# Pattern numbers packed in pairs for the sign stage: half the words read by TensorE, two numbers taken out of each by register arithmetic

### What is the reference?

```python
gate = sigmoid(einsum('hbi,ei->hbe', xh, proj_w) + proj_b)
gate = (gate > 0.5)                       # 8 bits per token: 256 possible patterns
w = einsum('hbe,heio->hbio', gate, weight)
y = einsum('hbi,hbio->hbo', sign(xh), sign(w))
y = y * scale
...
x = x + _L1_ffn_ref(_layernorm(x, axis=-1), ...)
```

### What was edited?

VectorE packs `block_pat` into `pat2` at the start of the stage: each word is 256 times the second number of a pair plus the first. TensorE waits for that once, reads 8 words per step where it read 16, and takes the two numbers out of each with an AND and a shift in registers. All else stays.

```diff
         BANKS = 4
+        pat2, b_pk = sb("pat2", [1, NB * PT // 2], I32), sem("patterns_paired")
...
                 pe.sem_inc(b_y, CREDIT)
+                pe.wait_ge(b_pk, 1)
 
                 def apply(q, r):
                     t = group(q, r)
-                    pats = load_indices(nc, block_pat[0:1, bass.ds(t * BG, BG)], PAT)
+                    two = load_indices(nc, pat2[0:1, bass.ds(t * (BG // 2), BG // 2)], PAT * PAT)
+                    pats = [v for w in two for v in (w & (PAT - 1), (w >> E1).with_bounds(min_val=0, max_val=PAT - 1))]
                     wait_loaded(pe, b_in[r], q)
...
                 v = nc.vector
                 dve.sem_inc(e_o, CREDIT)
+                twos = block_pat[:, :].rearrange("o (k c) -> o k c", c=2)
+                v.scalar_tensor_tensor(pat2[:, :], twos[:, :, 1], float(PAT), twos[:, :, 0], ALU.mult, ALU.add).then_inc(b_pk, 1)
                 link = Links(dve, e_l, 1)
```

### Where does the old version spend its time?

The page is one execution under the profiler, slowest core; times in us unless marked ns, Lnnn a source line. Parts: engine busy times, 40 slices in busy tenths (PEclk is TensorE's granted clock), DMA queues, the critical chain, the costliest instruction groups (busy, mean ns, idle before and its releaser), DMA issues. The chain is left out here.

```text
span 1535.7 us, 34109 instructions
## 1 busy us (share of the span) xinstructions
PE 1097.1 (71%) x7597; PEld 915.4 (60%) x7598; DVE 918.0 (60%) x4087; ACT 815.0 (53%) x2068; POOL 881.5 (57%) x962
## 2 busy tenths in 40 slices
PE   2777887784198988899999974999999972553100
PEld 1566676664077776787888863777778762543100
DVE  3588677784276665667777764789888760002222
ACT  0777676772044544565555533788878731553200
POOL 1357565667175666405555566767777471037776
PEclk9788889995599999999999996999999955555555
DMA  5333333321467666655555414544433103779744
GB/s 193 116 97 90 105 111 111 104 94 60 115 176 194 185 184 179 182 167 162 167 167 170 140 57 139 169 132 134 134 108 101 52 31 71 135 158 202 183 125 118
DMA packets 232340, 204.32 MB, mean 133 GB/s; under 512 B 93348, under 2 KB 174248, under 8 KB 231976
## 3 DMA queue, kind: packets, MB, share of 16 engines
q1 hardware_dynamic: 173576, 144.45, 33.4%
q0 software_dynamic: 25088, 44.09, 9.7%
q10 hardware_dynamic: 33568, 14.68, 4.1%
HBM read 89.74 MB, written 104.99 MB: 127 GB/s over the span
## 5 line engine op out<-in xcount | busy, mean ns | idle before, releaser
L942 POOL DMA_INDIRECT y_d<-yo,y_row x144 | 137.9, 957 | 139.8 <-DVE y_row L1101 70.0
L1687 POOL DMA_INDIRECT ye<-yb_d,slot x128 | 127.8, 998 | 125.4 <-DMA yb_d<-yb_s 86.7
L1008 PEld LDWEIGHTS bank<-w_s,hidT 128*128 128x128 f32 x1152 | 147.5, 191 | 63.9 <-issue 54.8
L1008 PE MATMUL bank<-w_s,hidT 128*128 x1152 | 155.8, 278 | 37.6 <-issue 33.8
L926 POOL DMA_INDIRECT xe_d<-x1s,ix x128 | 127.7, 998 | 57.2 <-issue 29.8
L1304 POOL DMA_INDIRECT sorted_d<-sx,slot x128 | 124.7, 974 | 60.9 <-issue 34.2
L1039 ACT ACTIVATE gate<-bank 128x256 f32<-128x256 f32 x288 | 94.8, 381 | 120.3 <-PE bank L988 95.0
L1082 DVE COPY hidT<-bank 128x512 f32<-128x512 f32 x144 | 99.5, 691 | 90.1 <-PE bank L997 85.5
L1752 DVE TENSOR_TENSOR oe<-ye,rows_b 128x512 f32<-128x512 bf16 x32 | 22.3, 696 | 218.7 <-DMA ye<-yb_d,slot 218.7
L1297 POOL DMA_INDIRECT yg<-y_d,slot x128 | 125.5, 981 | 45.6 <-issue 36.0
L479 POOL DMA_INDIRECT xe_d<-xn,ix x128 | 127.2, 994 | 39.2 <-issue 37.0
(11 more groups left out here) (257 smaller groups left out, 3033.2 us busy)
## 6 DMA issues: line engine op xcount, KB each, us to landing
xg<-xe_d SPq DMA_DIRECT2D x288, 66.0 KB
y_d<-yo SPq DMA_DIRECT2D x72, 128.0 KB
sorted_d<-zeros SPq DMA_DIRECT2D x32, 288.0 KB
xa<-in_xt_dram SPq DMA_DIRECT2D x32, 256.0 KB
xd<-in_xt_dram SPq DMA_DIRECT2D x32, 256.0 KB
x_d<-xo SPq DMA_DIRECT2D x32, 256.0 KB
x1s<-x_d SPq DMA_DIRECT2D x32, 256.0 KB
sgn_d<-sg SPq DMA_DIRECT2D x32, 256.0 KB
```

The source lines that it names most:

```text
L942: pool.indirect_dma_start(y2_d, bass.IndirectOffsetOnAxis(ap=y_row[:, r, k:k + 1], axis=0), yo[:, r, k, :], None).then_inc(y2_sc[r], 16)
L1008: last = mm(by[:, k * P:(k + 1) * P], hidT[:, r % 4, k, c * P:(c + 1) * P], w3_s[:, bass.ds(experts[k], 1), c, :].rearrange("p a c -> p (a ...
L1687: pool.indirect_dma_start(ye[:, t % 8, j, :], None, yb_d, bass.IndirectOffsetOnAxis(ap=slot1[:, t * G + j:t * G + j + 1], axis=0)).then_in ...
```

### How long did it take before?

| what | before |
|---|---|
| median of 3 runs | 1529.62 us (1528.5 to 1532.3) |
| profiled execution, its own time | 1537.5 us |
| span of the profiled execution | 1535.7 us |
| mean granted TensorE clock | 0.834 |
| TensorE busy | 1097.1 us (71%) |
| VectorE busy | 918.0 us (60%) |
| ScalarE busy | 815.0 us (53%) |
| GpSimd busy | 881.5 us (57%) |

### What happened to the run time?

The edit hardly moved the run time (+0.47%).

The change makes the kernel slower: 1538.86 us (median of 19 runs) against 1532.36 us before, measured on the same chips in 19 runs. The ratio is 1.0047, with a 95% interval of 1.0037 to 1.0057, or about 7.2 us (5.7 to 8.7 by the interval).

The account below looks back on a forecast made before the run. It took TensorE's 17 steps up to the store, then GpSimd's gathers, to bound the kernel. At most 0.65 us saved less 0.4 us returned, net about 0.2 us a step times 17, 3.4 us less: 1526.3 us, range 1518 to 1533.5.

Parts of the forecast that it names:

- Where the time is paid: TensorE's first 17 steps, 66.8 us up to the store releasing GpSimd, then GpSimd's gathers at about 1.3 us each.
- What the smaller load gives: Gap between TensorE's steps, taken for sixteen register loads: eight fewer, at most 80 ns each, save at most 0.65 us a step.
- What the extraction costs: Sixteen added register operations per TensorE step, an AND or shift per product, about 25 ns each: 0.4 us goes back.
- The slower case: TensorE's sequencer limits throughout, added operations cost some 60 ns each, step grows 0.35 us: 1535.5 us; slower 0.16.
- The packing on VectorE: One VectorE operation before the first product, which waits for its transposed load: well under a microsecond.

### Why was the prediction wrong?

The kernel became slower by 0.47% (1538.86 us against 1532.36) because the AND that takes the first number out of each packed word is an instruction of its own on TensorE's sequencer, ahead of a product that waits on that sequencer. With that AND alone put into the kernel before (16 words read, as ever) the kernel took 1542.36 us, 1.0059 (1.0038 to 1.0081) times before. With the AND replaced by a remainder, which is built into the address instruction that stands there anyway, the changed kernel was level with before: 1.0000 (0.9981 to 1.0019).

**That the sequencer sets the pace.** In the kernel before the products come about 125 ns apart, and TensorE's weight loads have records of 125 to 129 ns, so the weight loads could set that pace too. Against it stands that a small growth of the address instruction shows in full. With half the words read and nothing taken out of them, its records are mostly 51 and 55 ns long where they were 46, and the products come 129 and 133 ns apart (medians) where they came 124.

**Where the time is paid: right.** The prediction said that TensorE's steps count only until the store of step 16, 17 steps, and that GpSimd's gathers at 1.3 us each set the rest. After the change that stretch is 6.72 us longer in the trace (66.80 to 73.52 us from first product to store), the gathers go at the same rate, and the kernel lost about 7.2 us (5.7 to 8.7 by the interval). With the AND alone the stretch grew by 9.0 us and the kernel by 9.0 us, with the shift alone by 3.1 and 2.6 us.

**What the smaller load gives: right in what it pays for, the size only in part.** The prediction took the gap between steps for the register load, not for ScalarE as the trace's releaser had it, at no more than 80 ns a word, and eight words fewer for at most 0.65 us a step. The load fills the gap but for 0.23 us of 1.64, and its minimum fell from 1.10 to 0.59 us, 64 ns a word. With the load halved and nothing taken out of the words, the gap fell by 0.40 us, the step by 0.29 us, and the kernel took 0.9981 (0.9966 to 0.9995) times before, about 2.9 us less. In the changed kernel the mean gap fell by 0.66 us, from 1.64 to 0.98 us. That this agrees with 0.65 is in part luck: there the transfer engines were less busy (a share of 0.71, against 0.79 before and 0.85 with the load halved alone), and the load was shorter with them.

**What the extraction costs: wrong, and this term turned the sign.** The prediction put sixteen added operations at about 25 ns each, 0.4 us a step; no trace or run showed the 25 ns. The products became 1.02 us longer, which 16 operations at 64 ns would give. They are not alike. The shift became a division inside the address instruction and costs 38 ns (shift alone in the kernel before: products 2.30 to 2.61 us a step). The AND stands alone and costs 99 ns (AND alone: 2.30 to 3.00 us, with seven of the eight ANDs between products; the eighth is in the gap). A step so has 0.66 us less of gap and 1.02 us more of products: 0.36 us more, 5.7 us over the 16 starts and another 1.0 us up to the store of the last.

**A smaller part is the base.** The forecast of 1526.3 us was counted from 1529.62 us, the median of 3 runs before; 19 runs gave 1532.36. Of the 12.6 us between forecast and result 2.7 us are this.

**The slower case was told, and given too little weight.** The prediction named, as the strongest way to the other side, that the sequencer is the limit throughout, at 60 ns an operation and 0.35 us more a step. The step grew by 0.36 us. Slower by over 0.3% had been given a chance of 0.16, with nothing measured behind the 25 ns that argued against it.

**The rows that would have told it.** The price of a lone operation could be read from the trace of the kernel before. In the middle of each of its steps one lone register operation stands between two products: in one step read closely they lie 210 ns apart where the others lie 125 apart, so such an operation, there with a semaphore wait, costs about 85 ns (93 by the medians of 17 steps). The view of one source line gives the address instruction at 46 ns per product and the load at 1.25 us. That the AND would stand alone and the shift would not is seen in the built program. The mean of 144 ns a product that the prediction used hid all this: it is the length of the row, 2.3 us, over 16, and a row ends with the last product's own 0.3 us.

**Why 32 ns become 99.** The records of the AND are 32 ns long and it costs 99 ns. The Trainium skill (Perfetto Trace Analysis, section on the per-instruction lifecycle) says that the profiler shows of a sequencer-only instruction just its execution, and neither its fetch and decode nor its semaphore wait. The traces agree in this: a longer fused instruction costs what its record grew by (39 ns recorded, 40 ns paid with the remainder), and a separate one some 67 ns more than its record shows. What fills those 67 ns no run here shows.

**The packing on VectorE: no cost of it shows.** In the changed kernel the first product came 4.21 us after the first transposed load was issued, against 3.50 us before. The packing had ended before that load was issued (1284.89 us and 0.41 us long, the load at 1285.34). With the same wait and one such operation on VectorE the delay was 3.51 us (half the words, nothing taken out) and 3.44 us (remainder), and without either it was 3.67 us (AND alone) and 3.86 us (shift alone), so it varies by itself.

### What carries over to other kernels?

Where an engine's instructions come at the pace of its sequencer, one register instruction more in front of each costs more than its record shows (99 ns against 32 here): count instructions in the built program and not operators in the source, and prefer operators that fuse into the address arithmetic. Price such an operation where the trace of the old kernel already has one in the same place. A load of fewer words into registers pays only what is left once the words are taken apart again: with the cheapest way tried, the remainder, half the words took 0.53 us off the gap and taking them apart put 0.60 us on the products.

### What did the runs show of the hardware?

- A load into TensorE's registers takes a time by the word: 0.59 us for 8 and 1.10 us for 16 words at best, 64 ns for each word more. The Trainium skill (DMA: Bandwidth & Descriptors, section on latency and other measured facts) gives a floor of about 600 ns for such a load; the 8-word loads agree with it, no run here had fewer words, and the 16-word loads show that the count matters above it.
- The same load takes longer when the transfer engines are busier: for 8 words a median of 0.59, 0.72 and 0.81 us at a DMA share of 0.71, 0.76 and 0.85; for 16 words 1.11, 1.14 and 1.25 us at 0.68, 0.75 and 0.79. It fits this that a shorter step gave part of its gain back, since it also crowds the transfers. The cause was not tried apart.
- A bitwise AND in an index stood alone in the built program, at 99 ns, while a remainder or a division by a power of two went into the fused address instruction, at 38 to 40 ns each.
